# A fused eight-core transformer kernel: the first attention's probabilities turned by VectorE blocks and SBUF transfers instead of by TensorE

### Which function is being tuned?

```python
hidden_states = jnp.concatenate([context, latents], axis=1)      # 768 rows of 512
q = (latents @ Wq).reshape(b, q_len, 4, 8, 128)                  # 32 heads of 128
k = (hidden_states @ Wk).reshape(b, kv_len, 4, 128)
v = (hidden_states @ Wv).reshape(b, kv_len, 4, 128)
scores = jnp.einsum('bqhgd,bkhd->bhgqk', q, k) * scale
attn = jax.nn.softmax(scores, axis=-1)
out = jnp.einsum('bhgqk,bkhd->bqhgd', attn, v)
return out.reshape(b, q_len, 32 * 128) @ Wo
```

### Which lines change?

For the first 52 units (26 pairs of units, a pair is one head), T is replaced by three steps. TV: VectorE turns the 128x768 probabilities in 32x32 blocks. SH: SyncE issues 16 transfers from SBUF to SBUF for each pair, which carry the blocks to their partitions. PH: ScalarE makes the high parts and GpSimd the low parts, 128x768 for each unit. The last 12 units are turned by TensorE as before. PV now works on one head (18 matmuls of 256 columns), and comes five units after its pair's SH; the Wo steps, and the loads and splits of weights, move with it. There are three probability buffers instead of two, and the output weights of a group come in two transfers instead of one.

```diff
+UNITS = 8 * GROUPS
+SHUFFLED = 26
+BLOCK = 32
...
-    for u in range(units - 2):
-        out += [("S", u + 2), ("T", u), *early(r), ("X", u + 2)]
...
-        if r == 5:
-            out += [("PV", 2 * j)]
...
+    for n in range(UNITS // 2 - 2):
+        at(work, 2 * n + 7 if n < SHUFFLED else 2 * n + 2, [("PV", n)])
+    for u in range(UNITS - 2):
+        n = u // 2
+        out += [("S", u + 2)]
+        if n < SHUFFLED:
+            out += [("TV", u), *([("SH", n)] if u % 2 else [])]
+        else:
+            out += [("T", u)]
+        out += [*pieces.get(u, []), ("X", u + 2)]
+        if 0 <= u - 4 < 2 * SHUFFLED:
+            out += [("PH", (u - 4) // 2, u % 2)]
+        out += [*work.get(u, []), ("R", u + 2)]
...
# SyncE
+                elif k == "SH":
+                    n = step[1]
+                    sp.wait_ge(sem("tv"), c.at("tv"))
+                    if n >= 4:
+                        sp.wait_ge(sem("g_full"), multiplied[n - 4])
+                    for r in range(4):
+                        for a in range(4):
+                            b = (a + r) % 4
+                            sp.dma_start(PT_raw[n % 4][b * BLOCK:b * BLOCK + BLOCK, a, :, :, :], turned_32[n % 2][a * BLOCK:a * BLOCK + BLOCK, b, :, :, :])\
+                                .then_inc(sem(f"dma_sh{n % 4}"), 16)
...
# TensorE
+                    if block == 2 and n < SHUFFLED:
+                        pe.wait_ge(sem("ph_lo"), split_at[n])
...
+                        for kt in range(KVT):
+                            m = mm3(g[:, 0:SQ], over(VX, lambda t: t[:, kt, kv * HD:kv * HD + HD]), tuple(columns_of(n, part, kt) for part in range(2)),
+                                    kt == 0, kt == KVT - 1)
...
# ScalarE
+                elif k == "PH":
+                    _, n, half = step
+                    act.wait_ge(sem(f"dma_sh{n % 4}"), 16 * 16 * (n // 4 + 1))
+                    if n >= 2:
+                        act.wait_ge(sem("g_full"), multiplied[n - 2])
+                    at = slice(2 * half, 2 * half + 2)
+                    copy(PT_hi[n % 2][:, at, :, :, :], PT_raw[n % 4][:, at, :, :, :], ACT.Copy).then_inc(sem("ph_hi"), 1)
...
# VectorE
+                elif k == "TV":
+                    u = step[1]
+                    n = u // 2
+
+                    dve.wait_ge(sem("p_ready"), c.at("p_ready", -1))
+                    if n >= 2:
+                        dve.wait_ge(sem(f"dma_sh{(n - 2) % 4}"), 16 * 16 * ((n - 2) // 4 + 1))
+                    nc.vector.transpose(turned_32[n % 2][:, :, u % 2, :, :].rearrange("p a k q -> p k a q"),
+                                        probs(block, u)[:, :].rearrange("p (k a q) -> p k a q", a=4, q=BLOCK)).then_inc(sem("tv"), 1)
...
# GpSimd
+                elif k == "PH":
+                    _, n, half = step
+                    pool.wait_ge(sem("ph_hi"), c.at("ph_hi", 1))
+                    at = slice(2 * half, 2 * half + 2)
+                    lo_part(PT_lo[n % 4][:, at, :, :, :], PT_raw[n % 4][:, at, :, :, :], PT_hi[n % 2][:, at, :, :, :]).then_inc(sem("ph_lo"), 1)
```

More of the change, by code:

```diff
@@ L202, in adds @@
         return {"t_full": 2, "t_done": 2, "hi": 2}
+    if k == "TV":
+        return {"tv": 1}
+    if k == "SH":
+        return {f"dma_sh{step[1] % 4}": 16 * 16}
+    if k == "PH":
+        return {"ph_hi": 1, "ph_lo": 1}
+    if k == "WO":
+        return {f"dma_o{step[2]}": 16}
     if k == "GU":
@@ L287, in attention1_steps, with out_weights @@
 def attention1_steps():
-    units = 8 * GROUPS
-    per_kv = units // KV_HEADS[2]
+    per_kv = UNITS // KV_HEADS[2]
+    def out_weights(j, i):
+        return split(("B", "w_o2", j), 4)[2 * i:2 * i + 2]
     def brought(load, n):
@@ L296, in brought @@
         return [[("W", load), *parts[0:2]], *[parts[i:i + 2] for i in range(2, 2 * n, 2)]]
[L298 to L304, removed]
-           ("S", 0), ("S", 1), ("X", 0), ("R", 0), ("X", 1), ("R", 1), ("V", CT, 0), ("q", 0, 1)]
@@ L306, in attention1_steps @@
[L306 to L311, removed]
-    for u in range(units - 2):
-        j, r = divmod(u, 8)
-        more = j + 1 < GROUPS
-        out += [("S", u + 2), ("T", u), *early(r), ("X", u + 2)]
[L316 to L326, removed]
-        if r == 5:
-            out += [("PV", 2 * j)]
[L329 to L340, removed]
@@ L342, in attention1_steps, with projected, at @@
-    return out + [("W", ("B", "w_ex", 1)), ("W", ("A", "w_ex", 2)), ("T", units - 2), ("Wo", 0), ("T", units - 1), ("Wo", 1), ("PV", 2 * GROUPS - 1),
-                  ("Wo", 2), ("bn", 3, 0), ("Wo", 3), ("xn", 3, 0), ("bn", 3, 1)]
+    def projected(j, half):
+        return [("Wo", 2 * half, 2 * j + half), ("Wo", 2 * half + 1, 2 * j + half)]
+    pieces, work = {}, {}
+    def at(table, u, steps):
+        table.setdefault(u, []).extend(steps)
+    for i, part in enumerate(brought(("A", "w_q2", 1), 4)):
+        at(pieces, i, part)
@@ new lines, in attention1_steps @@
+    for j in range(GROUPS - 2):
+        for i, part in enumerate(brought(("A", "w_q2", j + 2), 4)):
+            at(pieces, 8 * j + 7 + i, part)
+    for i, part in enumerate(brought(("A", "w_ex", 0), 4)):
+        at(pieces, 55 + i // 2, part)
+    for j in range(GROUPS):
+        first = 4 if j == 0 else 59 if j == GROUPS - 1 else 8 * j + 5
+        second = 6 if j == 0 else 57 if j == GROUPS - 2 else 61 if j == GROUPS - 1 else 8 * j + 11
+        for i, u in enumerate((first, first + 1, second, second + 1)):
+            at(pieces, u, out_weights(j, i))
+            if j + 1 < GROUPS and i % 2:
+                at(pieces, u, [("WO", j + 1, i // 2)])
@@ new lines, in attention1_steps @@
+    at(work, 0, [("V", CT + 1, 0)])
+    at(work, 1, [("K", 1, 1)])
+    for g in range(2, KV_HEADS[2]):
+        at(work, per_kv * (g - 1) + 11, [("K", g, 0)])
+        at(work, per_kv * (g - 1) + 13, [("K", g, 1)])
+    for j in range(GROUPS - 1):
+        at(work, 8 * j + 4, [("q", j + 1, 0)])
+        at(work, 8 * j + 6, [("q", j + 1, 1)])
+    for j in range(GROUPS - 1):
+        at(work, 8 * j + 10, projected(j, 0))
+        at(work, 59 if j == GROUPS - 2 else 54 if j == GROUPS - 3 else 8 * j + 16, projected(j, 1))
@@ new lines, in attention1_steps @@
+    at(work, UNITS - 3, projected(GROUPS - 1, 0))
+    for n in range(UNITS // 2 - 2):
+        at(work, 2 * n + 7 if n < SHUFFLED else 2 * n + 2, [("PV", n)])
+    out = [("begin",), ("V", 0, 0), ("V", 1, 0), *turned(2), ("V", 2, 0), ("K", 0, 1), ("q", 0, 0), ("V", 3, 0), ("WO", 0, 0), ("WO", 0, 1),
+           ("S", 0), ("S", 1), ("X", 0), ("R", 0), ("X", 1), ("R", 1), ("V", CT, 0), ("q", 0, 1)]
+    for u in range(UNITS - 2):
[9 more added lines that the diff above has]
+        out += [*work.get(u, []), ("R", u + 2)]
@@ L346, in experts_steps @@
+    last = UNITS // 2 - 1
+    return out + [("T", UNITS - 2), *pieces[UNITS - 2], ("W", ("B", "w_ex", 1)), ("W", ("A", "w_ex", 2)), ("PV", last - 1), ("T", UNITS - 1), ("PV", last),
+                  ("Wo", 2, 2 * GROUPS - 1), ("bn", 3, 0), ("Wo", 3, 2 * GROUPS - 1), ("xn", 3, 0), ("bn", 3, 1)]
 def experts_steps():
@@ L518, in build_program @@
             OX = pair(scope, "OX", [P, 2, PAIR * SQ])
-            PT = [pair(scope, f"PT{i}", [P, KVT, PAIR * SQ]) for i in range(2)]
+            turned_32 = [sb(scope, f"turned_32_{i}", [P, 4, 2, KVT, BLOCK]) for i in range(2)]
+            PT_raw = [sb(scope, f"PT{i}_raw", [P, 4, 2, KVT, BLOCK]) for i in range(4)]
+            PT_hi = [sb(scope, f"PT{i}_hi", [P, 4, 2, KVT, BLOCK], F32R) for i in range(2)]
             VX = pair(scope, "VX", [P, KVT, D])
@@ L522, in build_program @@
             QX = pair(scope, "QX", [P, 2, PAIR * SQ])
-            prob = [sb(scope, f"prob{i}", [P, KV]) for i in range(2)]
+            prob = [sb(scope, f"prob{i}", [P, KV]) for i in range(3)]
+        with ExitStack() as scope:
+            sb(scope, "under_turned", [P, 5 * SLOT])
+            last_turned = pair(scope, "last_turned", [P, KVT, SQ])
+            PT_lo = [sb(scope, f"PT{i}_lo", [P, 4, 2, KVT, BLOCK], F32R) for i in range(4)]
         with ExitStack() as scope:
@@ L638, in probs, with pair_parts, columns_of, heads_of @@
         def probs(block, u):
-            return (prob if block == 2 else prob4)[u % 2]
+            return prob[u % 3] if block == 2 else prob4[u % 2]
+        def pair_parts(n):
+            if n % 2 == 0:
+                return tuple(t[:, 0:2 * KV].rearrange("p (k n) -> p k n", k=KVT) for t in w["C"])
+            return last_turned
+        def columns_of(n, part, kt):
+            if n < SHUFFLED:
+                t = PT_lo[n % 4][:, :, :, kt, :] if part else PT_hi[n % 2][:, :, :, kt, :]
+                return t.rearrange("p a u q -> p u a q")
+            return pair_parts(n)[part][:, kt, :]
         def turned_probs(block, u, part, half):
             if block == 2:
-                return PT[u // 4 % 2][part][:, 3 * half:3 * half + 3, (u % 4) * P:(u % 4) * P + P]
```

(58 more changed lines are left out.)

### What does the profiler show before the change?

One profiled execution on the slowest core, in us unless ns is written; L12 is line 12 of the kernel. 1 busy time (PEld: TensorE's weight loads), 2 busy tenths in 40 slices (PEclk: granted clock), 3 DMA queues, 4 the chain that ended last, 5 costly groups with the idle time before them and its releaser, 6 DMA issues.

```text
span 648.4 us, 10324 instructions; the slowest of 8 cores (644.0 to 648.4 us)
## 1 busy us (share of the span) xinstructions
PE 621.5 (96%) x3910; PEld 517.5 (80%) x3910; DVE 435.9 (67%) x810; ACT 332.5 (51%) x765; POOL 87.1 (13%) x106
## 2 busy tenths in 40 slices
PE   7899999999999999999999999999999999998986
PEld 3699779888888988889888768897978698886543
DVE  6777646877777777766868667754655577786424
ACT  3556526656565656655666534524755455543110
POOL 1100001212122212211212200000111110210000
PEclk8799999999999999999999999999999999999888
DMA  8555610302021111111120307496765556626700
GB/s 236 171 179 170 206 63 1 119 12 97 35 75 58 66 65 66 66 66 66 51 80 1 129 6 255 167 279 185 248 195 194 164 179 227 211 98 222 187 0 9
DMA packets 20224, 79.49 MB, mean 123 GB/s; under 512 B 2448, under 2 KB 7824, under 8 KB 13776
## 3 DMA queue, kind: packets, MB, share of 16 engines
q1 hardware_dynamic: 20176, 78.84, 38.0%
HBM read 78.70 MB, written 0.13 MB: 122 GB/s over the span
## 4 chain that ended last, share of the span: by engine, by line
PE 72%; DVE 14%; issue 6%; ACT 5%; DMA 2%; POOL 0%; SPq 0%; POOLq 0%; ACTq 0%; DVEq 0%
PE banks L779 16%; PE banks L780 16%; PE banks L781 16%; PE banks L1033 7%; PE banks L787 6%; PE banks L791 3%; PE banks L989 2%; PE banks L1103 2%; DVE w_A_lo L1547 2%; DVE nbias L1572 2%; DVE PT_lo L1401 1%; PE banks L1067 1%; DVE w_B_lo L1547 1%; DMA raw_B<-in_w_v 1%; PE banks L1124 1%
## 5 line engine op out<-in xcount | busy, mean ns | idle before, releaser
L1786 POOL TENSOR_SCALAR prob<-prob,rinv 128x768 f32<-128x768 f32 x80 | 76.0, 950 | 355.9 <-DVE rinv L1576 355.9
L1350 ACT ACTIVATE PT_hi<-banks 128x384 fp32r<-128x384 f32 x160 | 69.9, 490 | 44.5 <-PE banks L1033 44.3
L1343 ACT ACTIVATE prob<-banks,nbias 128x768 f32<-128x768 f32 x80 | 72.4, 905 | 31.3 <-DVE nbias L1572 30.6
L1401 DVE TENSOR_TENSOR PT_lo<-banks,PT_hi 128x384 fp32r<-128x384 f32 x160 | 81.2, 550 | 7.3 <-ACT PT_hi L1350 7.2
L1572 DVE TENSOR_REDUCE nbias<-banks 128x1 f32<-128x768 f32 x80 | 75.2, 942 | 0.0
L1033 PE MATMUL banks<-ident,prob 128*128 128x128 f32 x480 | 66.9, 275 | 3.5 <-DVE PT_lo L1401 2.1
L1033 PEld LDWEIGHTS banks<-ident,prob 128*128 128x128 f32 x480 | 53.4, 139 | 9.5 <-issue 5.6
L779 PE MATMUL banks<-KX_hi,QX_hi 128*128 128x512 f32 (+1 forms) x160 | 55.5, 347 | 0.0
L780 PE MATMUL banks<-KX_lo,QX_hi 128*128 128x512 f32 (+1 forms) x160 | 54.1, 338 | 0.0
L781 PE MATMUL banks<-KX_hi,QX_lo 128*128 128x512 f32 (+1 forms) x160 | 53.9, 337 | 0.0
L779 PE MATMUL banks<-PT_hi,VX_hi 128*128 128x512 f32 (+1 forms) x144 | 52.7, 366 | 0.0
(11 more groups left out here) (299 smaller groups left out, 1540.1 us busy)
## 6 DMA issues: line engine op xcount, KB each, us to landing
raw_A<-in_w_q SPq DMA_DIRECT2D x10, 1024.0 KB, 5.9
raw_B<-in_w_o SPq DMA_DIRECT2D x8, 1024.0 KB, 6.0
scale<-in_scale_w SPq DMA_DIRECT2D x6, 1024.0 KB, 7.1
raw_A<-in_w_ex SPq DMA_DIRECT2D x4, 1024.0 KB, 6.1
raw_B<-in_w_ex SPq DMA_DIRECT2D x4, 1024.0 KB, 6.5
raw_F<-in_w_o SPq DMA_DIRECT2D x4, 1024.0 KB, 9.0
raw_G<-in_w_o SPq DMA_DIRECT2D x4, 1024.0 KB, 8.5
raw_A<-in_w_gu SPq DMA_DIRECT2D x6, 512.0 KB, 4.1
```

Of the source, the lines that this page charges most:

```text
L1343: copy(probs(block, u)[:, :], S[u % 2], ACT.Exp, bias=nbias[:, u % 4:u % 4 + 1], accum_out=rsum[:, u % 4:u % 4 + 1]).then_inc(sem("exp"), 1)
L1350: copy(turned_probs(block, u, 0, half), src, ACT.Copy).then_inc(sem("hi"), 1)
L1401: tt_(dst, src, f32(hi_), ALU.subtract).then_inc(sem(done), 1)
L1786: nc.gpsimd.tensor_scalar(p[:, :], p[:, :], rinv[:, u % 4:u % 4 + 1], 1.0, ALU.mult, ALU.mult)\
```

### How fast was the old version?

| what | value |
|---|---|
| time, median of 3 runs | 650.45 us (649.16 to 712.43) |
| span of the profiled execution, slowest core (the only time of its own that it has) | 648.4 us; all cores 644.0 to 648.4 |
| PE busy | 621.5 us (96%), 3910 matmuls |
| DVE, ACT, POOL busy | 435.9 (67%), 332.5 (51%), 87.1 us (13%) |
| share of PE in the chain that ended last | 72% |
| Attention1's steady part | from 160 to 360 us 47 units are scored, one each 4.26 us; granted clock 1.00 |
| T: 128x128 piece on PE (480, of which 384 in Attention1) | 275 ns each, pipelined |
| T: high part, ScalarE 128x384; low part, VectorE 128x384 (two of each in a unit) | 490 ns; 550 ns |
| largest score, VectorE 128x768 | 942 ns |
| GpSimd: division 128x768; one addition of two 128x512 operands | 950 ns; 1277 ns |
| ScalarE: high part of a 128x512 weight piece, between 160 and 360 us | 632 ns |

### What did the forecast say?

TensorE was taken to set the pace before, SyncE to be tightest after, 0.15 us a unit above TensorE: 650.5 - 34 (pieces) + 8 (SyncE) + 4 (filling, waits) is about 628 us, range 612 to 662.

### Faster or slower?

The kernel now needs 24.6% more time.

| | before | with the change |
|---|---|---|
| median (lowest to highest) | 650.46 us (649.16 to 712.43) | 809.16 us (807.75 to 810.25) |
| ratio, 95% interval | 1 | 1.2456 (1.2426 to 1.2485) |
| span of the profiled execution, slowest core | 648.4 us | 805.9 us (its own time: 807.75) |
| first to 64th division on GpSimd (Attention1's units) | 100.3 to 367.0: 266.7 us | 98.5 to 526.9: 428.4 us |
| TensorE busy | 621.5 us (96%) | 611.4 us (76%) |

All of the loss lies in Attention1: its units take 162 us longer, the kernel 159. TensorE has less work and stands idle for a quarter of the span. In some executions, whatever the kernel, the cores of one die show a lower granted clock than those of the other and the time is longer: ratios leave these out, and for four transfers a pair and nothing else, where the traced execution is one of them (0.90 against 0.945), rows are of the other die.

The account below looks back on a forecast made before the run.

Parts of the forecast that it names:

- The 34 us to be gained: TensorE in 52 units: six pieces leave, 0.58 us plus 0.08 of matmul hold, 0.66 us a unit, all on the path.
- The new work elsewhere: Per unit, other engines come close to TensorE's pace: VectorE about 2.95 us, GpSimd 2.8, ScalarE about 2.6.
- an issue every 0.45 us: SyncE's transfers: 16 issues make 7.2 us a pair, about 7.5 with weight loads, 3.75 a unit.
- the sum: Whole kernel: 650.5 - 34 for pieces + 8 for SyncE + 4 for pipeline filling and waits, about 628 us.
- The way to the other side: Issues of 0.6 us or more, or block transpose 1.9: TensorE idles every unit, about 675 us; slower by over 2%: 0.18.
- TensorE alone would bring 616 us: With the pieces gone, TensorE's pace falls from 4.26 to 3.6 us a unit, the kernel to 616 us.
- The value products: TensorE's value products: twice as many, each with half the columns, at unchanged cost.

### Why the prediction of 628 us was wrong

The main cause of the 809 us: SyncE needs 10.0 us to issue the 16 transfers of a pair of units, in one order with the weight loads, so that the units wait for the issues and, once in eight units, for a load that stands behind them. Four issues instead of 16 and the query weights' load five units earlier together bring the kernel to 657 us on one chip and 663 on another, within 1% of the kernel before; the four issues alone leave 715, the earlier load alone 727. (The runs with four issues leave the blocks on their partitions, which at 16 issues changed nothing: 806.)

Point by point:

- The 34 us to be gained: TensorE paces the kernel before, and the six pieces of 52 units take 0.66 us a unit. The size is right: put back into TensorE's stream they again took 0.57 us from their first start to the next product, and held the matmul behind by 0.08. That they come off the time failed, by the steps below.
- The new work elsewhere was sized well: the block transpose was estimated at 0.94 us and took 0.97; GpSimd's subtraction at 1.9 and took 1.90; ScalarE's two copies of 0.49 became one of 0.84. None of these engines was busy for more than 20 of the 40 us from 200 to 240.
- Mis-sized: an issue every 0.45 us, 7.2 us for a pair of units. That was read from three loads at the kernel's start, the shortest there: the issues behind them held SyncE for up to 3.70 us (below), so this stretch did not give one price for an issue. Behind the new transfers an issue follows every 0.63 us, 10.0 us a pair (0.61 each for four that span 128 partitions). With the load out of the way, this alone made a unit 5.5 us and the kernel 727.

```profile
3.60 0.70 SPq L695 DMA_DIRECT2D raw_C<-in_w_k  x1
4.34 1.42 SPq L735 DMA_DIRECT2D raw_A<-in_w_gu  x1
6.59 3.70 SPq L697 DMA_DIRECT2D gate_raw<-in_gate_w  x1
```

- Missing: the sum took SyncE's issues and weight loads as work that adds up, not as one order that other engines wait in. Before, SyncE was idle and issued the query weights as soon as their buffer was free. With the change the load stands behind the transfers, and ScalarE, which takes its steps in order too, waited 23.9 us for it while TensorE waited 21.5. Moving only the load gave back 82 us; with four issues but the load in its place, 10.1 to 10.9 us of the wait remained.
- The way to the other side was named (issues of 0.6 us or more, 4.8 us a unit, about 675 us) and came true in its first half, but it was priced by the issues alone: without the wait for the load the measured price was 727 us, and that wait brought it to 809. The range of 612 to 662 left out even the 675.
- "TensorE alone would bring 616 us" took the clock as given. With four issues and the earlier load together TensorE was busy for 40 of 40 us from 160 to 280, at a granted clock of 0.81 on one die (cores 0 to 3) of one chip and 0.84 to 0.87 on that of another; the kernel before, traced on a third chip, had 1.00. With the pieces put back as well, on the first of these chips, the clock was 0.97 to 1.00 and the kernel only 10 us slower, not 34: the clock's return gave back about 24 of the 34. At 0.81, 512 columns followed each other every 0.26 us instead of 0.23. The kernel before shows 0.81 too, from 610 us to its end on core 0. It lies between the engine's two levels of 1.2 and 2.4 GHz. The Trainium skill's page "TensorE: Matmul & The Clock Gate" (section "Seeing it yourself") tells of a peak-current limiter that holds a whole die at 13/16 of the clock; 13/16 is 0.8125, and the trace agrees as far as it goes, with 0.81 on all four cores of one die and 0.86 to 0.91 on the other die's. That this limiter was at work is not shown by a run here.
- The value products were taken to keep their cost. A head's 18 matmuls take 2.18 us (242.87 to 245.05) where half of a product of two heads took about 2.04 before (274.14 to 278.31, less the 0.09 by which the pieces held it, halved): some 4 us over 26 heads.

### What carries over to other kernels?

Count an engine that only issues transfers as an engine: its time is the number of issues times the distance between issues of the same kind that follow each other directly, and every load behind them in the same order starts later by that much. Where the trace has no issue of that kind, take the range of those it has, not the shortest. Ask of each step that waits for a load where the load now stands in its issuer's order. And where TensorE already has no idle time, a removed stretch of its work need not come off the time: look at the granted clock of the new stream before counting it.

### What did the runs show of the hardware that was not expected?

- The issue of a 1 MB load takes SyncE 0.33 us after an idle stretch and 0.58 directly behind transfers between SBUF buffers. These take 0.59 each, 0.63 from start to start; 48 KB on 32 partitions and 192 KB on 128 hardly differ (0.63 and 0.61). At the kernel's start single issues held SyncE for 0.38 to 3.70 us. Why they differ is open. The Trainium skill's page "DMA: Bandwidth & Descriptors" (section "Issuing engines are not separate DMA queues") calls the time to initiate a DMA "usually small relative to the DMA itself"; here an issue took 0.59 us of the 2.0 to the transfer's landing, and since landings overlap and issues do not, a pair's 16 issues took 10.0 us, so for these transfers the measurement decides otherwise.
- At 16 issues a pair, carrying blocks across partitions costs the same as leaving them: 809.2 and 806.0 us, 2.0 us to landing in both.
- Two streams that keep TensorE busy for 40 of 40 us got clocks of 0.81 and of 0.98 to 1.00 on the same core of one chip, with 0.66 us of 128x128 pieces a unit as the only difference in what TensorE was given.
